# Aggregation of a graph layer on one core: seven products of quadrants in place of eight, outputs transposed, five row blocks

**Profiler page.** One profiled execution on the slowest core, in us unless ns is written; L12 is line 12 of the kernel. 1 busy time (PEld: TensorE's weight loads), 2 busy tenths in 40 slices (PEclk: granted clock), 3 DMA queues, 4 the chain that ended last, 5 costly groups with the idle time before them and its releaser, 6 DMA issues.

```text
span 305.9 us, 4489 instructions
## 1 busy us (share of the span) xinstructions
PE 296.8 (97%) x1296; PEld 140.2 (46%) x1296; DVE 209.0 (68%) x522; ACT 167.9 (55%) x229; POOL 30.1 (10%) x43
## 2 busy tenths in 40 slices
PE   8897999999999999999999999999999999999993
PEld 7643444444444444444444444444444444444441
DVE  3475787873686677677777666777777666777774
ACT  1376677777355566666655556666655555663000
POOL 0334344444200000000000000000000000000000
PEclk9999999999999999999999999999999999999999
DMA  6788889633198879878887988797987885001010
GB/s 190 253 272 312 312 330 420 264 137 137 29 319 321 310 269 423 292 301 308 330 307 287 394 320 321 261 418 277 291 343 320 312 282 235 0 0 69 17 34 17
DMA packets 13334, 76.76 MB, mean 251 GB/s; under 512 B 1552, under 2 KB 3216, under 8 KB 5136
## 3 DMA queue, kind: packets, MB, share of 16 engines
q1 hardware_dynamic: 11744, 72.49, 64.4%
q10 hardware_dynamic: 1584, 4.20, 3.4%
HBM read 72.48 MB, written 4.19 MB: 251 GB/s over the span
## 4 chain that ended last, share of the span: by engine, by line
PE 93%; DVE 3%; DMA 1%; issue 1%; ACT 1%; DVEq 0%; ACTq 0%
PE acc L579 70%; PE ps_zs L522 18%; PE ps_ht L516 2%; DMA x_sb<-x 1%; DVE h_space L467 1%; PE ps_zs L504 1%; DVE mask L393 1%; PE acc L541 1%; DVE moments L347 0%; PE acc L532 0%; DVE z L388 0%; ACT s_sb L263 0%; ACT h_space L252 0%; DVE w_fold L479 0%; DVE w_fold L482 0%
## 5 line engine op out<-in xcount | busy, mean ns | idle before, releaser
L579 PE MATMUL acc<-z,mask 128*128 128x512 f16 x1024 | 222.1, 379 | 0.0
L579 PEld LDWEIGHTS acc<-z,mask 128*128 128x128 f16 x1024 | 97.8, 98 | 117.5 <-issue 0.6
L322 ACT ACTIVATE mask<-raw,steep_bias 128x2048 f16<-128x2048 int32 x56 | 109.1, 1999 | 0.0
L316 ACT COPY w_fold<-acc 128x256 f32<-128x256 f32 x32 | 11.9, 373 | 102.2 <-PE acc L579 102.2
L522 PE MATMUL ps_zs<-w_fold,h_space 128*128 128x512 f32 x128 | 60.7, 598 | 2.0 <-DVE z L388 2.0
L467 DVE TENSOR_TENSOR h_space<-h_space 128x1024 f16<-128x1024 f16 (+2 forms) x96 | 45.1, 470 | 3.3
L467 DVE TENSOR_TENSOR h_space<-mask 128x2048 f16<-128x2048 f16 x32 | 39.0, 1220 | 0.6
L244 POOL TENSOR_TENSOR s_sb<-s_sb,bias 128x256 f32 x32 | 27.0, 845 | 42.6 <-ACT s_sb L263 42.6
L472 DVE TENSOR_SCALAR deg<-ps_ht 128x1 f32<-128x1 f32 x32 | 5.1, 158 | 37.7 <-PE ps_ht L584 37.7
L522 PEld LDWEIGHTS ps_zs<-w_fold,h_space 128*128 128x128 f32 x128 | 21.9, 190 | 19.0 <-issue 15.5
L262 ACT CAST z<-ps_zs 128x256 f32 (+1 forms) x32 | 11.9, 372 | 21.7 <-PE ps_zs L522 21.6
(11 more groups left out here) (45 smaller groups left out, 83.1 us busy)
## 6 DMA issues: line engine op xcount, KB each, us to landing
raw<-adj_t SPq DMA_DIRECT2D x64, 1024.0 KB, 6.0
x_sb<-x SPq DMA_DIRECT2D x8, 512.0 KB, 4.5
out<-x_sb ACTq DMA_DIRECT2D x7, 512.0 KB, 7.7
mask<-w_comb SPq DMA_DIRECT2D x2, 256.0 KB, 5.6
out<-x_sb ACTq DMA_DIRECT2D x4, 128.0 KB, 1.7
mask<-w_nb_t SPq DMA_DIRECT2D x1, 256.0 KB, 4.1
mask<-w_self_t SPq DMA_DIRECT2D x1, 256.0 KB, 5.3
mask<-b_comb SPq DMA_DIRECT2D x1, 128.0 KB, 5.9
```

The lines of the kernel that those rows point to most:

```text
L322: nc.scalar.activation(mask_halves[:, slot, :], raw[:, slot, :], ACT.Sigmoid, bias=steep_bias[:], scale=2 * STEEP).then_inc(converted, 1)
L579: last = nc.tensor.matmul(acc[b][:, :], mask[:, k, j * P:(j + 1) * P], z[:, j, :], start=(j == 0), stop=(j == T - 1))
```

**Timings so far.**

| what | value |
|---|---|
| time, median of 3 | 308.48 us (307.9 to 309.65) |
| span of the profiled execution | 305.9 us |
| PE busy | 296.8 us (97%) |
| DVE busy | 209.0 us (68%) |
| ACT busy | 167.9 us (55%) |
| POOL busy | 30.1 us (10%) |
| DMA moved | 76.76 MB, mean 251 GB/s |
| chain that ended last | PE 93%, DVE 3%, DMA 1% |

**Task.**

```python
mask = (adj > 0).astype(x.dtype)                 # adj: 4096 x 4096, int32, zeros and ones
deg = jnp.sum(mask, axis=1, keepdims=True)
h = jnp.maximum(layernorm(x), 0.0)               # x: 4096 x 256, float32
agg = mask @ h / jnp.maximum(deg, 1.0)
self_f = h @ W_self + b_self
nb_f = agg @ W_nb + b_nb
out = relu(jnp.concatenate([self_f, nb_f], axis=-1) @ W_comb + b_comb)
return x + out
```

**Patch.** The mask and z are cut in two halves each way, and mask @ z is formed from seven products of quadrants (the Winograd form of Strassen's method) in place of eight. VectorE makes four sums S1 to S4 of mask quadrants for every unit of the adjacency, and four sums T1 to T4 of the quadrants of z once. The operands are turned round: pieces of z (128 x 128, high and low part) are stationary, the mask is moving, and the output comes transposed, 128 features by 256 or 512 nodes. The 2048 columns of outputs of a half go in five blocks of 256, 512, 512, 512 and 256. The first block's sums are woven into the making of z, two groups behind. The seven products of a block lie in seven banks; VectorE combines them with eight additions, then scales by the reciprocal degree, which goes through DRAM to be spread over all partitions. x is loaded a second time, transposed (4 MB), for the residual; GpSimd adds it and stores. The adjacency streams through four buffers of 1 MB and a ring of three masks; a unit is two loads. GpSimd takes the small steps of the normaliser.

The diff, cut to its core:

```diff
-LIMIT = 1024.0
+LIMIT = 256.0
...
+PAIRS = 16
+GROUPS = 8
...
+HALF = COLS // 2
+WIDTHS = (HALF, COLS, COLS, COLS, HALF)
+STARTS = (0, 256, 768, 1280, 1792)
+BLOCKS = len(WIDTHS)
+UNITS_OF = (4, 8, 8, 8, 4)
+FIRST = (0, 4, 12, 20, 28)
+LAST = (3, 11, 19, 27, 31)
+UNITS = 32
+RAWS = 4
...
+A11, A12, A21, A22, S1, S4, S2, S3 = range(8)
+T1, T2, T3, T4, B21, B22, B11, B12 = range(8)
+P1, P6, P7, P5, P2, P4, P3 = range(7)
+PRODUCTS = ((P1, A11, B11), (P6, S2, T2), (P7, S3, T3), (P5, S1, T1), (P2, A12, B21), (P4, A22, T4), (P3, S4, B22))
+QUARTERS = ((1, 1), (0, 0), (1, 0), (0, 1))
...
+            def load_raw(step):
+                if step >= RAWS:
+                    sp.wait_ge(converted, step - RAWS + 1)
+                sp.dma_start(raw[:, step % RAWS, :], adj_t[step]).then_inc(raw_landed[step % RAWS], 16)
...
+            for step in range(RAWS, 2 * UNITS):
+                load_raw(step)
...
+            def take_high(g):
+                act.wait_ge(t_ready, g + 1)
+                nc.scalar.copy(ops[:, :, 2 * g:2 * g + 2, 0, :], parts[:, g % 2, 0:7, :, :]).then_inc(high_ready, 1)
...
+            def convert(step):
+                u, s = step // 2, step % 2
+                act.wait_ge(raw_landed[step % RAWS], 16 * (step // RAWS + 1))
+                if u >= RING:
+                    act.wait_ge(unit_done, u - RING + 1)
+                if u == RING - 1:
+                    act.wait_ge(wn_ready, 1)
+                    act.wait_ge(cols_ready, 2)
+                nc.scalar.activation(mask[:, u % RING, A11:A22 + 1, s * COLS:(s + 1) * COLS],
+                                     raw[:, step % RAWS, :].rearrange("p (q n) -> p q n", q=4), ACT.Sigmoid,
+                                     bias=steep_bias[:], scale=2 * STEEP).then_inc(converted, 1)
...
+            for g in range(GROUPS):
+                take_z(g)
+                if g + 2 < GROUPS:
+                    normalise(g + 2)
+                take_high(g)
+                take_s(g)
+                if g < 6:
+                    convert(g)
+                else:
+                    convert(2 * g - 6)
...
+            for u in range(FIRST[1] + 1, UNITS):
+                convert(2 * u)
+                convert(2 * u + 1)
+                for b in range(BLOCKS - 1):
+                    if u == FIRST[b + 1] + 1 and b == 0 or u == FIRST[b + 1] and b > 0:
+                        take_p1(b)
+                    for k in range(4):
+                        if u == min(LAST[b] + 4 + k, UNITS - 1):
+                            take_relu(b, k)
+            take_p1(BLOCKS - 1)
...
+            def b_side(g):
+                f = parts[:, g % 2]
+                dve.wait_ge(z_ready, 2 * g + 2)
+                nc.vector.tensor_tensor(f[:, T1], f[:, B12], f[:, B11], ALU.subtract).then_inc(t1_ready, 1)
+                nc.vector.tensor_tensor(f[:, T3], f[:, B22], f[:, B12], ALU.subtract)
+                dve.wait_ge(t1_ready, g + 1)
+                nc.vector.tensor_tensor(f[:, T2], f[:, B22], f[:, T1], ALU.subtract).then_inc(t2_ready, 1)
+                dve.wait_ge(t2_ready, g + 1)
+                nc.vector.tensor_tensor(f[:, T4], f[:, B21], f[:, T2], ALU.subtract).then_inc(t_ready, 1)
+            def take_low(g):
+                dve.wait_ge(high_ready, g + 1)
+                t = slice(2 * g, 2 * g + 2)
+                nc.vector.tensor_tensor(ops[:, :, t, 1, :], parts[:, g % 2, 0:7, :, :], ops[:, :, t, 0, :],
+                                        ALU.subtract).then_inc(low_ready, 1)
...
+            def a_side(u):
+                m = mask[:, u % RING]
+                dve.wait_ge(converted, 2 * u + 2)
+                nc.vector.tensor_tensor(m[:, S1], m[:, A21], m[:, A22], ALU.add).then_inc(s1_ready, 1)
+                nc.vector.tensor_tensor(m[:, S3], m[:, A11], m[:, A21], ALU.subtract).then_inc(s3_ready, 1)
+                dve.wait_ge(s1_ready, u + 1)
+                nc.vector.tensor_tensor(m[:, S2], m[:, S1], m[:, A11], ALU.subtract).then_inc(s2_ready, 1)
+                dve.wait_ge(s2_ready, u + 1)
+                nc.vector.tensor_tensor(m[:, S4], m[:, A12], m[:, S2], ALU.subtract).then_inc(s4_ready, 1)
+                b = block_of(u)
+                first_of_block = u == FIRST[b]
+                target = counts if first_of_block else counts_pair
+                if first_of_block and b > 0:
+                    dve.wait_ge(deg_summed, b)
+                dve.wait_ge(s4_ready, u + 1)
+                nc.vector.tensor_tensor(target[:, :, :], m[:, S1:S4 + 1, 0:COLS], m[:, S1:S4 + 1, COLS:2 * COLS],
+                                        ALU.add).then_inc(pair_counted, 1)
+                dve.wait_ge(pair_counted, u + 1)
+                if not first_of_block:
+                    nc.vector.tensor_tensor(counts[:, :, :], counts[:, :, :], counts_pair[:, :, :],
+                                            ALU.add).then_inc(counted, 1)
...
+            def combine(b):
+                def done(i):
+                    i = {P6: P6, P7: P5, P5: P5, P2: P4, P4: P4}[i] if b == 0 else i
+                    dve.wait_ge(product_done[i], b + 1)
+                dve.wait_ge(p1_ready, b + 1)
+                done(P6)
+                nc.vector.tensor_tensor(comb(b, 3), product_out(b, P6), comb(b, 1), ALU.add).then_inc(u2_ready, 1)
+                done(P7)
+                dve.wait_ge(u2_ready, b + 1)
+                nc.vector.tensor_tensor(comb(b, 2), product_out(b, P7), comb(b, 3), ALU.add).then_inc(u3_ready, 1)
+                done(P5)
+                dve.wait_ge(u3_ready, b + 1)
+                nc.vector.tensor_tensor(comb(b, 4), product_out(b, P5), comb(b, 2), ALU.add).then_inc(c22_ready, 1)
+                nc.vector.tensor_tensor(comb(b, 3), product_out(b, P5), comb(b, 3), ALU.add).then_inc(u4_ready, 1)
+                done(P2)
+                nc.vector.tensor_tensor(comb(b, 1), product_out(b, P2), comb(b, 1), ALU.add).then_inc(c11_ready, 1)
+                done(P4)
+                dve.wait_ge(c22_ready, b + 1)
+                nc.vector.tensor_tensor(comb(b, 2), product_out(b, P4), comb(b, 2), ALU.add).then_inc(c21_ready, 1)
+                dve.wait_ge(unit_done, LAST[b] + 1)
+                dve.wait_ge(u4_ready, b + 1)
+                nc.vector.tensor_tensor(comb(b, 3), product_out(b, P3), comb(b, 3), ALU.add).then_inc(c12_ready, 1)
...
+            def add_self(b, k):
+                side, half = QUARTERS[k]
+                c = quarter(b, side, half)
+                if b == BLOCKS - 1:
+                    dve.wait_ge(rd_last_landed, 16)
+                else:
+                    dve.wait_ge(rd_landed, 16 * (b + 1))
+                dve.wait_ge((c22_ready, c11_ready, c21_ready, c12_ready)[k], b + 1)
+                nc.vector.scalar_tensor_tensor(out=c, in0=c, scalar=unscale_col[:, 0:1], in1=rdeg_of(b, side),
+                                               op0=ALU.mult, op1=ALU.mult).then_inc(scaled_ready, 1)
+                dve.wait_ge(scaled_ready, 4 * b + k + 1)
+                nc.vector.tensor_tensor(wide(c), wide(c), own(b, side, half), ALU.add).then_inc(pre_ready, 1)
+            def finish_last(k):
+                b = BLOCKS - 1
+                side, half = QUARTERS[k]
+                target = x_out(b)[:, half, side, :]
+                dve.wait_ge(xt_last_landed, 16)
+                dve.wait_ge(pre_ready, 4 * b + k + 1)
+                nc.vector.scalar_tensor_tensor(out=target, in0=quarter(b, side, half), scalar=0.0, in1=target,
+                                               op0=ALU.max, op1=ALU.add).then_inc(out_last_ready, 1)
...
+            for g in range(GROUPS):
+                if g >= 2 and g % 2 == 0:
+                    a_side(g // 2 - 1)
+                if g + 1 < GROUPS:
+                    take_ht(g + 1)
+                b_side(g)
+                if g + 3 < GROUPS:
+                    take_moments(g + 3)
+                take_low(g)
+            a_side(3)
+            for u in range(FIRST[1], UNITS):
+                a_side(u)
+                for b in range(BLOCKS - 1):
+                    if u == FIRST[b + 1]:
+                        degree(b)
+                        combine(b)
+                    for k in range(4):
+                        if u == (LAST[b] + 2 + k if b < BLOCKS - 2 else LAST[b] + 2 + k // 2):
+                            add_self(b, k)
+            b = BLOCKS - 1
+            degree(b)
+            combine(b)
+            for k in range(4):
+                add_self(b, k)
+                finish_last(k)
...
+            def sum_group(g):
+                u, e = g // 2, g % 2
+                if e == 0:
+                    pe.wait_ge(converted, 2 * u + 2)
+                pe.wait_ge(low_ready, g + 1)
+                for p, slot, o in PRODUCTS:
+                    if e == 0 and p in (P6, P7, P5, P3):
+                        pe.wait_ge({P6: s2_ready, P7: s3_ready, P5: s1_ready, P3: s4_ready}[p], u + 1)
+                    for s in range(2):
```

(258 more changed lines are left out.)

557 lines of the change are left out of this document (253 added, 304 removed).

**Effect.** The kernel now needs 5.6% more time.

The kernel became slower: 325.89 us median (323.01 to 328.19, 4 runs) against 308.19 us (306.57 to 309.65) measured beside it, a ratio of 1.0555 with a 95% interval of 1.0488 to 1.0622. The ratio is of the fast runs alone, which leave out the slowest of the four, 328.19 us, and the profile after is of that slowest run. It has a span of 326.4 us against 305.9. First the head of the page after: busy us (share of the span), then 40 slices.

A forecast was written before the change was run, and what follows sets the result against it. TensorE was taken to bound the kernel: 308.5 us less 27.7 of aggregation plus 3 of tail is 284, plus 9 for waits and less hidden weight loads: 293 us, 8 in 10 between 285 and 306.

The forecast's parts named there:

- The saving: TensorE's aggregation: 896 matmuls' worth of 512 columns for 1024, at 0.217 us each, so 27.7 us less.
- VectorE's load: Unit of a wide block: six float16 operations, 4.15 us, plus combining, estimated 1.5 us: 5.6 of 6.07 us, tight but under.
- Weight loads under the 256-column matmuls: TensorE's 256-column matmuls: weight loads less hidden, with no size of their own, inside the 9 us added with waits.
- the degrees' way through DRAM: Tail: this trip and four quarters in a row behind the last product together add about 3 us.
- all waits 9 us in one sum: Waits in the woven stage and in the transfers, and weight loads less hidden, add 9 us together.
- The first z product: Kernel before the change: TensorE runs without a gap from this product at 16.2 us to the end of z at 79.1.
- The rival that was named: Transfers stay at 317 GB/s: some 59 MB left at about 106 us take 186 us, kernel ends at 312; slower 0.13.
- The estimate of 373 GB/s at a full share: DMA queues: 317 GB/s took a share of 0.85, so they saturate near 373 GB/s; the need is about 370.

**Why the prediction was wrong.**

The forecast was 293 us (285 to 306), faster; the change made the kernel 5.6% slower, 325.89 us.

**The main cause.** VectorE works in its program's order. The scaling of a finished block needs the reciprocal degrees, which go out to DRAM and come back spread over all partitions; behind the first three blocks that took 14 to 17 us while the adjacency streamed. The scaling stood in VectorE's order before the mask sums of a unit that TensorE needed sooner. VectorE waited 26.1 us for the degrees in all. TensorE stood for 16.1 us behind the first three blocks until the mask sum S2 was done, in the 4 us behind each of these gaps the granted clock was 0.50 to 0.60, and the matmuls of the four later blocks took 8.5 us longer in all. With the scaling put two units later, and nothing left out, the kernel took 304.91 us, 1.3% faster than before the change; with the wait for the degrees taken out (the division left out, every operation in its place) it took 299.12 us, TensorE's waits for S2 fell from 20.9 to 3.1 us, and the matmuls took 7.8 us less.

**What was right.** The saving: 896 matmuls' worth of 512 columns for 1024 at 0.217 us each is 27.7 us, and the stages of the trace give 28.0. VectorE's load was put at about 5.6 us in a unit of 6.07 and held to fit: without the wait for the degrees VectorE was busy for 44.4 us in 48 us of a wide block, which is 5.6 in 6.07, and TensorE ran there without a gap. With some 36 us of VectorE's work, most of the counting of degrees, taken away instead, the kernel still took 321.21 us. In the last block the load did not fit: two scalings fall into one unit there (some 7 us with the sums, estimated from six sums at 0.69 and two scalings with their additions at 1.44), and gaps of 4.8 us (3.1 without the wait for the degrees) are left. Weight loads under the 256-column matmuls cost little: 224 of them took 25.6 us, 0.114 each, where half of 0.2166 is 0.108.

**The step that failed.** The prediction put the degrees' way through DRAM into the tail alone ("the tail grows by about 3 us") and gave all waits 9 us in one sum. It weighed VectorE by its busy time in a unit, and did not follow its order of work to see what stands behind a wait. The trip occurs behind every block, and behind the first three of the five TensorE had to stand for it. Where 9 us of waits were foreseen for the whole kernel, 30.3 us were lost in the four later blocks alone: 20.9 in waits, of which 16.1 behind the three trips, 8.5 in matmuls at a lower clock, for which the sum had no term, and 0.9 in the rest.

**The smaller terms.** The woven stage lost 7.4 us over the sum of its parts, with 5.4 us of it waits of the self products for ScalarE's copies of z; behind the longest of these waits, 3.13 us, a group of them took 5.11 us for 3.60 to 3.70 at a granted clock of 0.73 (the rest was not isolated). The tail is 11.3 us, 6.6 more than before where 3 were forecast; without the wait for the degrees it is 8.2. The first z product came at 18.3 us, 4.2 later than before, and the sum had no term for it; 2.3 of the 4.2 are a longer wait of TensorE for the weights w_comb (2.62 us for 0.29), the rest was not isolated. Before the change it had come at 14.1, not at 16.2 as the prediction said, since the row it read was the first long piece of the chain and not the first product.

**The rival that was named.** The way to slower was to be the transfers, held at 317 GB/s, with 312 us (106 and 186 make 292; how the other 20 divide over the last unit and the tail was not said). They went beyond: with the scaling later they moved 410 and 414 GB/s with a share of 1.01, and TensorE was busy for 54.8 of those 55 us. The estimate of 373 GB/s at a full share fits one stretch of that run (375 at 1.01) and is too low for the other two. So the kernel became slower, but for another reason than the one that was named for it.

**What to carry to other kernels.**

A busy share under 100% says that an engine has time, not that it has it when it is wanted: go through each engine's own order, and for every wait ask what stands behind it and who needs that. Put the use of a result that takes a trip through DRAM behind the work that others need sooner: two units later were worth 21 us here. Later is not better everywhere: the same move made the tail 3.9 us longer. Price such a trip by transfers made while the stream runs, not by a quiet moment (14 to 17 us here against 6.8), and look at what stands before it in its own queue. An eighth less of matmuls is quickly spent: 20.9 us of gaps and 8.5 of slower matmuls took all of the 28.0 us that were saved.

**What the runs showed that was not expected.**

A store of 2 or 4 KB to DRAM on GpSimd's queue took 5.6 to 13.3 us to be done while the adjacency streamed; one of 2 KB at the end of the kernel, on SyncE's queue, took 2.7 to 3.1. Fuller transfers alone don't explain the long ones. With the wait for the degrees taken out, the stores of 4 KB were made at a DMA share of 0.98 to 1.02 and took a median of 5.6 us, for 6.1 in the changed kernel. With the scaling moved, the median was 12.2, and there each of these stores was issued directly behind a load of 1 MB of x on the same queue, as in the rows below; in the changed kernel and without the wait for the degrees some 10 us lay between the two.

```profile
160.27 0.76 POOL L357 DMA_DIRECT2D parts<-x_t  x1 [5.71 <-DMA out<-parts]
161.03 0.72 POOL L341 DMA_DIRECT2D rd_dram<-rdeg  x1
```

That the store stood behind the load in its queue is the likely reason; no run tested it. The Trainium skill ("DMA: Bandwidth & Descriptors", "Latency and other measured facts") says that the latency of HBM goes from 0.2 to 2 us at high load and makes most of a transfer's fixed cost. The direction agrees with the rows of 5.6 to 8.6 us under the stream beside 2.7 to 3.1 at the end, though size and queue differ there too; the size here is larger, and what part of it is queueing behind the adjacency was not measured.

VectorE's mask sums take 0.68 or 0.69 us in most units, but 1.21 to 2.27 where GpSimd's addition of x runs at the same time, as in these rows of the changed kernel's timeline near the end (S1 at L500, S2 at L503):

```profile
303.19 1.76 POOL L352 TENSOR_TENSOR parts<-parts 128x512 f32<-128x512 f32 x1 [4.02 <-ACT parts L409]
303.74 1.76 DVE L500 TENSOR_TENSOR mask<-mask 128x1024 f16<-128x1024 f16 x1
...
305.83 1.39 POOL L352 TENSOR_TENSOR parts<-parts 128x512 f32<-128x512 f32 x1
306.03 1.74 DVE L503 TENSOR_TENSOR mask<-mask 128x1024 f16<-128x1024 f16 x1
```

The Trainium skill ("SBUF — State Buffer", "SBUF: two separate sides") says that VectorE and GpSimd share a pair of ports by an exclusive lock, held for a whole instruction, where VectorE reads two operands from SBUF and GpSimd reads SBUF too. The rows agree: each of the two VectorE operations ends 0.55 us after GpSimd's, with 0.69 us as its length elsewhere. All 13 mask sums after 100 us that took over 0.8 us overlap such an addition. Over the kernel this shows in S2's mean of 932 ns beside 717 to 752 for the other sums; in the wide blocks it did not stop TensorE once the wait for the degrees was gone, but in the last block TensorE waited even then for 3.08 us behind an S1 and an S2 that took 1.76 and 1.75 us.
